# Full attention: the rows of negative maxima go to all partitions through device memory

### Which function is being tuned?

```python
Q = (X @ Wq).reshape(n, s, NUM_GROUPS, HEADS_PER_GROUP, KEY_WIDTH)
K = (X @ Wk).reshape(n, s, NUM_GROUPS, KEY_WIDTH)
V = (X @ Wv).reshape(n, s, NUM_GROUPS, VALUE_WIDTH)
raw = jnp.einsum('bsgwe,btge->bstgw', Q, K * scale)
attn = jax.nn.softmax(raw, axis=2)
A = jnp.einsum('bstgw,btge->bsgwe', attn, V).reshape(n, s, NUM_HEADS * VALUE_WIDTH)
return X + A @ Wpost
```

### What does the change do?

A row now goes through device memory. `negate` writes its eight columns into a tile of 32 columns, VectorE transposes 32x32 blocks of it (`turn`), SyncE stores the four pieces (8 x 32 values each) to device memory, waits for them, and loads 4 KB back broadcast to 128 partitions, which is 512 KB written to SBUF for a block. `spread` and `keep_row` are gone, and waits on them are replaced.

```diff
+        nm = m.sb("nm", [P, 2, 32])
+        nmT = m.sb("nmT", [P, 2, 32])
...
+        @block.sync
+        def _(sp):
+            for j in range(BLOCKS):
+                sp.wait_ge(k.turned, j + 1)
+                if j > 1:
+                    row_wait(sp, j - 2)
+                for b in range(4):
+                    sp.dma_start(kept[j % 2, :, b, :], nmT[32 * b:32 * b + 8, j % 2, :]).then_inc(k.row_out, 16)
+                sp.wait_ge(k.row_out, 64 * (j + 1))
+                if j > 1:
+                    wait(sp, k.filled_act, fills_by(KEYS * (j - 1) - 2))
+                    wait(sp, k.filled_dve, fills_by(KEYS * (j - 1) - 1))
+                sp.dma_start(row[:, j % 2], kept[j % 2].rearrange("(h q) b i -> h (q b i)", h=2).partition_broadcast(P))\
+                  .then_inc(k.row_in[j % 2], 16)
...
-            def spread(j, h):
-
-                if h == 0:
-                    pe.wait_ge(k.negated, j + 1)
-                    pe.wait_ge(k.qr_kept, min(j + 2, BLOCKS))
-                    wait(pe, k.added, j - 1)
-                else:
-                    pe.wait_ge(k.row_kept, 2 * j + 1)
-                for i in range(4):
-                    last = pe.transpose(psW[:, i * P:(i + 1) * P], nm[:, j % 2, i, h:h + 1].broadcast_to([P, P]), g.ident[:])
-                last.then_inc(k.turned, 1)
...
-                if dl in (5, 6) and exists(j + 1):
-                    spread(j + 1, dl - 5)
...
-                dve.tensor_reduce(nm[:, j % 2], mx[:, j % 2], axis=AX.X, op=ALU.max, negate=True)\
-                   .then_inc(k.negated, 1)
+                dve.tensor_reduce(nm[:, j % 2, 0:8].rearrange("p (h q) -> p q h", h=2), mx[:, j % 2], axis=AX.X,
+                                  op=ALU.max, negate=True).then_inc(k.negated, 1)
+
+            def turn(j):
+                if j == 0:
+                    dve.wait_ge(k.zeroed, 2)
+                dve.wait_ge(k.negated, j + 1)
+                wait(dve, k.row_out, 64 * (j - 1))
+                dve.transpose(nmT[:, j % 2, :], nm[:, j % 2, :]).then_inc(k.turned, 1)
...
-            def keep_row(j, h):
-                act.wait_ge(k.turned, 2 * j + h + 1)
-                wait(act, k.filled_act, fills_by(KEYS * (j - 1) - 2) if j > 1 else 0)
-                wait(act, k.filled_dve, fills_by(KEYS * (j - 1) - 1) if j > 1 else 0)
-                act.copy(row[:, j % 2, h, :], psW[:]).then_inc(k.row_kept, 1)
...
-                if dl in (6, 7) and exists(j + 1):
-                    keep_row(j + 1, dl - 6)
```

More of the change, by code:

```diff
@@ L1415, in __init__ @@
         self.turned = sem("turned")
-        self.row_kept = sem("row_kept")
+        self.row_out = sem("row_out")
+        self.row_in = [sem("row_in0"), sem("row_in1")]
         self.scored = sem("scored")
@@ L1498, in b_heads_phase @@
         mx = m.sb("mx", [P, 2, 4, 2, 4])
-        nm = m.sb("nm", [P, 2, 4, 2])
+        nm = m.sb("nm", [P, 2, 32])
+        nmT = m.sb("nmT", [P, 2, 32])
         row = m.sb("row", [P, 2, 2, BANK])
@@ L1512, in b_heads_phase @@
         half = (slice(0, B_HD), slice(B_HD, P))
+        kept = nc.dram_tensor("b_kept_rows", [2, 8, 4, 32], F32, kind="Internal").ap()
         scale = 1.0 / math.sqrt(B_HD)
@@ L1525, in exists, with row_wait @@
             return 0 <= j < BLOCKS
+        def row_wait(eng, j):
+            eng.wait_ge(k.row_in[j % 2], 16 * (j // 2 + 1))
+        @block.sync
[12 more added lines that the diff above has]
+                  .then_inc(k.row_in[j % 2], 16)
         @block.gpsimd
         def _(pool):
+            pool.memset(nm[:], 0.0).then_inc(k.zeroed, 1)
             pool.memset(ones[:], 1.0).then_inc(k.zeroed, 1)
@@ L1557, in queries @@
             def queries(j):
-                wait(pe, k.qr_kept, min(j, 1))
-                wait(pe, k.row_kept, 2 * (j - 1))
+                wait(pe, k.qr_kept, j)
+                wait(pe, k.added, j - 3)
                 if chunk_of(j - 3):
@@ L1583, in score @@
                     pe.wait_ge(k.kT_kept, 4 * (group(j) + 1))
-                    pe.wait_ge(k.row_kept, 2 * j + 2)
                     if n == 0:
@@ L1608, in total @@
                 pe.wait_ge(k.qr_kept, min(j + 4, BLOCKS))
-                pe.wait_ge(k.row_kept, 2 * min(j + 2, BLOCKS))
                 wait(pe, k.added, j)
@@ L1637, in _ @@
             queries(0)
-            pe.wait_ge(k.zeroed, 1)
+            pe.wait_ge(k.zeroed, 2)
             for d in times:
@@ L1661, in _ @@
                     project(j - 1)
-                if dl in (5, 6) and exists(j + 1):
-                    spread(j + 1, dl - 5)
                 if dl == 7 and chunk_of(j):
                     gr, c = chunk_of(j)
-                    pe.wait_ge(k.row_kept, 2 * j + 4)
+                    pe.wait_ge(k.added, j)
                     keys_of(gr, c, psW[:])
@@ L1682, in negate @@
                 dve.wait_ge(k.topped, (j + 1) * KEYS)
-                wait(dve, k.turned, 2 * (j - 1))
-                dve.tensor_reduce(nm[:, j % 2], mx[:, j % 2], axis=AX.X, op=ALU.max, negate=True)\
-                   .then_inc(k.negated, 1)
+                wait(dve, k.turned, j - 1)
+                dve.tensor_reduce(nm[:, j % 2, 0:8].rearrange("p (h q) -> p q h", h=2), mx[:, j % 2], axis=AX.X,
[6 more added lines that the diff above has]
+                dve.transpose(nmT[:, j % 2, :], nm[:, j % 2, :]).then_inc(k.turned, 1)
             def invert(j, i):
@@ L1708, in fill @@
                 j = n // KEYS
-                dve.wait_ge(k.row_kept, 2 * j + 2)
+                row_wait(dve, j)
                 dve.wait_ge(k.exped, n - 1)
@@ L1719, in _ @@
                     negate(j + 1)
+                    turn(j + 1)
                 for i in range(2):
@@ L1749, in values @@
                    .then_inc(k.v_kept, 1)
-            def keep_row(j, h):
-                act.wait_ge(k.turned, 2 * j + h + 1)
-                wait(act, k.filled_act, fills_by(KEYS * (j - 1) - 2) if j > 1 else 0)
-                wait(act, k.filled_dve, fills_by(KEYS * (j - 1) - 1) if j > 1 else 0)
-                act.copy(row[:, j % 2, h, :], psW[:]).then_inc(k.row_kept, 1)
             def fill(n):
                 j = n // KEYS
-                act.wait_ge(k.row_kept, 2 * j + 2)
+                row_wait(act, j)
                 if n < 2:
```

### Where does the old version spend its time?

One profiled execution on the slowest core, in us unless ns is written; L12 is line 12 of the kernel. 1 busy time (PEld: TensorE's weight loads), 2 busy tenths in 40 slices (PEclk: granted clock), 3 DMA queues, 4 the chain that ended last, 5 costly groups with the idle time before them and its releaser, 6 DMA issues. The chain is left out here.

```text
span 2557.8 us, 48888 instructions
## 1 busy us (share of the span) xinstructions
PE 2215.5 (87%) x18008; PEld 1184.0 (46%) x18008; DVE 1903.8 (74%) x2680; ACT 1729.8 (68%) x3665; POOL 1583.7 (62%) x994
## 2 busy tenths in 40 slices
PE   3677479887867999999999999999999957888797
PEld 1464247745763333333333333333333324675486
DVE  6767797687674777778878878778788649668775
ACT  3663388677752777777777777777777739777785
POOL 3000382274220999899889998899999969226622
PEclk9888799998986999999999999999999979899898
DMA  2100002001200000000000000000000010210021
GB/s 81 44 5 2 28 1 64 20 14 32 52 24 0 1 1 1 1 1 1 1 1 1 1 1 1 1 1 1 1 1 1 1 28 1 51 33 14 22 48 32
DMA packets 37699, 39.11 MB, mean 15 GB/s; under 512 B 14724, under 2 KB 26136, under 8 KB 37464
## 3 DMA queue, kind: packets, MB, share of 16 engines
q1 hardware_dynamic: 37464, 35.98, 5.7%
HBM read 15.52 MB, written 1.05 MB: 6 GB/s over the span
## 5 line engine op out<-in xcount | busy, mean ns | idle before, releaser
L1541 POOL TENSOR_TENSOR bh_acc<-bh_acc,bh_pt 128x1024 f32<-128x1024 f32 x448 | 1059.2, 2364 | 106.7 <-ACT bh_pt L1776 50.8
L1678 DVE TENSOR_REDUCE bh_mx<-bh_psM 128x2 f32<-128x1024 f32 x512 | 622.2, 1215 | 249.5 <-PE bh_psM L1574 249.5
L1776 ACT ACTIVATE bh_pt<-bh_psS 128x1024 f32<-128x1024 f32 x512 | 496.8, 1022 | 275.6 <-PE bh_psS L1589 274.8
L1601 PE MATMUL bh_psO<-bh_pt,bh_v 128*64 128x512 f32 x2048 | 495.7, 605 | 0.0
L1589 PE MATMUL bh_psS<-bh_qT,bh_kT 64*128 64x512 f32 x2048 | 484.2, 591 | 1.4 <-ACT bh_psS L1764 1.4
L1764 ACT COPY bh_psS<-bh_row 128x1024 f32<-128x1024 f32 x321 | 324.9, 1030 | 0.0
L1574 PE MATMUL bh_psM<-bh_kr,bh_qr 64*128 64x512 f32 x1024 | 268.1, 518 | 20.9 <-DVE bh_mx L1678 16.6
L1589 PEld LDWEIGHTS bh_psS<-bh_qT,bh_kT 64*128 64x128 f32 x2048 | 193.9, 186 | 142.2 <-issue 94.5
L1711 DVE COPY bh_psS<-bh_row 128x1024 f32<-128x1024 f32 x191 | 232.7, 1219 | 30.1 <-ACT bh_pt L1776 30.0
L1574 PEld LDWEIGHTS bh_psM<-bh_kr,bh_qr 64*128 64x128 f32 x1024 | 105.0, 186 | 307.1 <-issue 302.4
L1601 PEld LDWEIGHTS bh_psO<-bh_pt,bh_v 128*64 128x64 f32 x2048 | 124.2, 136 | 221.4 <-issue 203.1
(11 more groups left out here) (463 smaller groups left out, 4353.2 us busy)
## 6 DMA issues: line engine op xcount, KB each, us to landing
f_wqkv<-in_wqkv SPq DMA_DIRECT2D x6, 768.0 KB, 4.2
f00b_vs<-f_V SPq DMA_DIRECT2D x32, 128.0 KB, 2.4
f01b_vs<-f_V SPq DMA_DIRECT2D x32, 128.0 KB, 2.4
f10b_vs<-f_V SPq DMA_DIRECT2D x32, 128.0 KB, 2.4
f11b_vs<-f_V SPq DMA_DIRECT2D x32, 128.0 KB, 2.4
g_tab<-in_tables SPq DMA_DIRECT2D x1, 2048.0 KB, 9.0
f_w<-in_w SPq DMA_DIRECT2D x4, 341.0 KB
a_v<-a_v SPq DMA_DIRECT2D x8, 144.0 KB, 2.7
```

The source lines that it names most:

```text
L1541: pool.tensor_tensor(acc[:, j % 2], acc[:, j % 2], pt[:, n % RING], ALU.add).then_inc(k.summed, 1)
L1601: last = pe.matmul(psO[half[h], :], v[:, kt, gr * B_HD:(gr + 1) * B_HD], pt[:, n % RING, h, :], start=kt == 0, stop=kt == KEYS - 1)
L1678: dve.tensor_reduce(mx[:, j % 2, q, :, c], psM[:], axis=AX.X, op=ALU.max).then_inc(k.topped, 1)
L1776: act.activation(pt[:, n % RING], psS[:, 2 * (n % 2):2 * (n % 2) + 2, :], ACT.Exp).then_inc(k.exped, 1)
```

### What were the times without the change?

| what | before |
|---|---|
| time, median of three runs | 2562.07 us |
| profiled execution, its own time | 2559.6 us |
| its span | 2557.8 us |
| PE busy over the span | 2215.5 us (87%) |
| VectorE (DVE) busy | 1903.8 us (74%) |
| ScalarE (ACT) busy | 1729.8 us (68%) |
| GpSimd (POOL) busy | 1583.7 us (62%) |
| HBM read, written | 15.52 MB, 1.05 MB |
| `keep_row` copies (L1755) | 64, 37.5 us busy, 817.7 to 2028.6 us |

### Faster or slower?

Change in run time: -1.4%.

The changed kernel takes 2526.86 us, the median of four runs (2523.95 to 2528.46), against 2561.97 us for the kernel before in the same comparison (2559.44 to 2562.1). The ratio is 0.9864, with a 95% interval of 0.9847 to 0.9881: 1.4% faster, some 35 us.

The account below looks back on a forecast made before the run. TensorE was taken to bound the attention: 31 blocks, each losing two spreads worth 1.18 us, give 36.6 us; 2562.1 - 36.6 + 1 = 2526 us, range 2517 to 2541.

Parts of the forecast that it names:

- TensorE's time as the gain: Full attention: TensorE, busy 199.56 of 200 us, sets the pace, so removing two spreads a block shortens the stage by 36.6 us.
- the price of a spread: Turns of a block: 4.83 us with a spread, 4.24 without, so 0.59 us each and 1.18 us a block.
- a DMA round trip that hides: From negate to the new row's fill: stores plus 512 KB load take 7 to 9 us within 18.8 us.
- the room that GpSimd has: Attention blocks: GpSimd needs 91% of the old period, about 94% of one near 38.6 us, and should just keep up.
- The rival: Row's broadcast load: round trip passes 18.8 us by some 3 us less 1.2; about 2618 us; slower given 0.09.
- the 1 us that I added for it: New VectorE transpose: 1 us added to the forecast time in the sum.
- my own bound of a tenth of a microsecond a block: New VectorE transpose, about 0.18 us: with VectorE idle a fifth of the time, at most this should show.
- the upper part of the range: Forecast up to 2541 us: GpSimd's sums may hold back the exponentials through the ring of four tiles.

### Why was the prediction nearly right, and the step that missed?

I forecast 2526 us (2517 to 2541); the kernel takes 2526.86. Three steps held: TensorE's time as the gain, the price of a spread, and a DMA round trip that hides. One missed, the room that GpSimd has. That the median meets the forecast within 1 us is in part luck, as the sum below shows.

The main cause is TensorE's time. In 200 us of the attention TensorE was busy 199.56, and the change takes eight transposes a block out of its stream, four in each of two `spread` steps. With those transposes put back alone, their result unused, the kernel took 2561.59 us, 1.0001 of the time before; with the removed ScalarE copies put back alone it took 2527.16 us, the changed kernel's time. A block fell from 38.62 to 37.45 us, by 1.17 us, which is what the two turns (eighths of a block) with a spread lost: 4.96 to 4.37 us, and 4.83 to 4.25.

I had priced a spread by the difference between a turn with and one without it, 0.59 us, and not by the 0.65 us that the trace shows as the duration of its four matmuls. That held: the same turn went from 4.83 to 4.25 us. Matmul ends in the trace are modelled, and neighbours overlap.

I had said that the DMA round trip would hide. It did, and it was shorter than I said: about 6.3 us from the maximum to the landed row, where I had 7 to 9, in a gap of 17.7 us. The rival, a broadcast load that reads one 4 KB piece 128 times and passes the gap, fell: the 512 KB landed in 3.7 us (3.4 to 4.0). I had also priced this rival too low. The old gap of 18.8 us shrinks by 1.2 us by itself, so a round trip 3 us longer than 18.8 would have added some 3 us to an old block by my estimate, and not 3 less 1.2; no run has such a trip. The work around the transfer did not slow either: VectorE's maxima stayed at a mean of 1215 ns, GpSimd's sums at 2365 ns (2364 before), the products with the values at 605.

The new transpose on VectorE takes 212 ns and lies in an idle spell: VectorE's wait before its next maximum fell from 0.51 to 0.28 us, and the turn that holds the transpose lasts 5.34 us, 5.33 before. So the 1 us that I added for it is not there; nor did that 1 us follow from my own bound of a tenth of a microsecond a block, which over 31 blocks is up to 3 us. The Trainium skill, in "VectorE: DVE Perf Modes", The three transpose paths, says that VectorE's transpose works on 32x32 blocks only, each for itself; the kernel agrees with it, as its row comes out in four pieces and needs four stores, issued in 1.28 us.

The step that missed is that "GpSimd needs 91% of the old period and about 94% of one shorter by 1.2 us", by which I took it to keep up with some 6% to spare. I counted busy time. Of a block's 15 sums, 14 wait for the one before and start 2.51 us apart, the first has no such wait and starts 2.32 us behind its predecessor, and one is busy 2.365 us; together they take 37.43 us, and the new block is 37.45. There was no room. This cost nothing in the steady blocks: with GpSimd's sums cut to half their columns the block stayed at 37.45 us. It cost something where TensorE has less to do, in the last two blocks, in the middle of which the scores for the maxima run out. They lasted 35.70 + 31.71 us before and 36.08 + 33.11 after; with half sums they are 35.69 + 31.71 and 35.13 + 31.71. So GpSimd did not lead there before the change, and does now.

So the sum of the gain, which I had as 31 blocks at 1.18 us less 1 us for the transpose, 35.6 us, comes out of the traces like this. Thirty blocks gave 1.17 us each, 35.1 us. The thirty-first, the block before the last, would have given 0.56 us, as it does with half sums: its two spreads stood behind the last of the scores for the maxima, where a turn doesn't get shorter than 4.08 us and a spread was worth 0.29 us. GpSimd took 2.4 us in the last two blocks (36.08 + 33.11 against 35.13 + 31.71); over the whole spans it is 2.2, as the second block is 0.2 us longer with half sums. That makes 33.3 us from the first score to the next stage. The medians lie 35 us apart, with an interval of 30 to 39 us; runs of one kernel lie up to 10 us apart (2556 to 2566 for the kernel before), so they can't tell 33.3 from 35.6, and their nearness to my sum is luck.

I gave GpSimd as the reason for the upper part of the range, holding back the exponentials through a ring of four tiles. The ring is what held, but at the end of the stage alone: in the last block six of 16 exponentials start 0.12 us behind the end of the sum that frees their tile. The ends of the range, 2517 and 2541, I had not worked out from any term. The longer distance between sums comes with the wait of each for the last: within one trace the sums that have it start 2.51 us apart and those without it 2.32. No run took the wait away, so whether the chain would be shorter without it is open. The Trainium skill bears on whether it may go: "GPSIMD Engine Reference", 2.1 Instruction dispatch, says that each of GpSimd's cores works on its own 16 partitions and goes on to the next instruction without waiting for the other cores, and asks for a wait where one core reads what another wrote. The trace agrees as far as the first sum of a block starts 0.05 us ahead of its predecessor's recorded end. The sums of this kernel read what the sum before wrote on the same partitions; no run here shows whether they would be right without the wait.

### What carries over to other kernels?

Work taken from an engine that is busy 99.8% of a steady stretch is worth its share of the stream, read as the difference between two turns with and without it; a round trip by DMA of 6.3 us cost nothing where the order of the work gave it a gap of 17.7 us. Before counting on the gain, measure each next engine's chain by the distance from start to start, not by its busy share: GpSimd at 94% by busy time was full. Look also at the last turns of a stage, where the leading engine has less to do and the next one leads.

### What did the runs show that I had not expected?

Two engines of the changed kernel now have a block of the same length, TensorE 37.45 us (shown with GpSimd's sums cut to half) and GpSimd's chain of 15 sums 37.43 us, so in blocks that project no keys a further cut on TensorE alone should find nothing to gain; that was not tried.

GpSimd's summing costs most behind the stage's last block: half-size sums took 8.4 us off the stretch from the last copy of the output to the next stage in both kernels (20.3 to 11.9 us), and the kernel before fell from 2562.12 to 2551.81 us. Of these 10.3 us the traces show 8.6 between the first score and the next stage (1261.31 to 1252.71); the rest is within the spread of the runs.

The ramp ahead of the first score varies by itself. The first score came at 827.41 us in the trace of the kernel before, at 829.41 after, and at 830.64 in the kernel before with half sums, whose ramp is the same work. The mean granted clock from 760 us on was 0.62 (to 829 us) in the first of these and 0.57 (to 831 us) in the last; the clock stands at 0.5 or 1.0 of full speed (1.2 or 2.4 GHz), and these are means of both. Those 3 us between two ramps of the same work belong to no change.
